# Earlier tile list and a longer ring of cell copies ahead of the first expert layer

**Trace summary.** One profiled execution on the slowest core, in us unless ns is written; L12 is line 12 of the kernel. 1 busy time (PEld: TensorE's weight loads), 2 busy tenths in 40 slices (PEclk: granted clock), 3 DMA queues, 4 the chain that ended last, 5 costly groups with the idle time before them and its releaser, 6 DMA issues.

```text
span 1013.1 us, 18703 instructions
## 1 busy us (share of the span) xinstructions
PE 953.2 (94%) x4754; PEld 620.4 (61%) x4755; DVE 562.0 (55%) x2431; ACT 398.9 (39%) x1256; POOL 360.9 (36%) x475
## 2 busy tenths in 40 slices
PE   8998999997988989879999999999999999999997
PEld 3457565554555555534444447888767767767764
DVE  5777758887558789763433442556733333333332
ACT  3643366656555576201111111222524344334332
POOL 3576015666772351113343340333312221211212
PEclk9995699999898999979999999999999999999999
DMA  7864923345236355447898746994745445545431
GB/s 259 262 249 120 343 63 85 94 141 131 56 58 203 128 166 173 147 168 198 196 213 200 183 102 216 351 387 168 222 99 119 102 95 114 115 85 112 100 70 38
DMA packets 82065, 160.35 MB, mean 158 GB/s; under 512 B 17479, under 2 KB 22743, under 8 KB 80464
## 3 DMA queue, kind: packets, MB, share of 16 engines
q1 hardware_dynamic: 45712, 95.39, 28.9%
q0 software_dynamic: 24832, 42.71, 20.5%
q10 hardware_dynamic: 11456, 21.51, 6.5%
HBM read 102.17 MB, written 69.00 MB: 169 GB/s over the span
## 4 chain that ended last, share of the span: by engine, by line
PE 68%; issue 12%; DVE 11%; DMA 4%; DVEq 2%; SPq 1%; ACT 1%; POOL 1%; ACTq 1%; POOLq 0%
PE ps L730 55%; PE ps L736 4%; PE ps L785 2%; DVE R L1662 2%; DVE R L1686 2%; PE ps L792 1%; PE ps L804 1%; PE ps L742 1%; DMA R<-m_buf 1%; DVE R L1651 1%; DMA R<-rows 1%; DMA R<-in_x_t 1%; PE ps L1018 1%; PE ps L827 1%; PE ps L1020 1%
## 5 line engine op out<-in xcount | busy, mean ns | idle before, releaser
L730 PE MATMUL ps<-R 128*128 128x128 f32 (+4 forms) x2768 | 680.1, 401 | 6.4 <-ACT R L1324 1.4
L730 PEld LDWEIGHTS ps<-R 128*128 128x128 f32 x2768 | 416.3, 192 | 219.5 <-issue 202.4
L704 POOL DMA_INDIRECT out_x<-R,tok_i x39 | 60.6, 1554 | 228.0 <-DVEq L2126 138.3
L1324 ACT ACTIVATE R<-ps,inv_f 128x128 f32<-128x128 f32 x156 | 44.5, 368 | 174.8 <-PE ps L730 159.3
L633 POOL DMA_INDIRECT rows<-R,slot_i x64 | 63.8, 997 | 132.8 <-ACT lg L1288 62.8
L704 POOL DMA_INDIRECT acc<-R,tok_i x39 | 60.6, 1555 | 113.4 <-DVE R L2037 110.3
L736 PE MATMUL ps<-ident,R 128*128 128x128 f32 x440 | 66.5, 282 | 20.1 <-issue 7.2
L1146 ACT ACTIVATE R<-R,nmx 128x384 f32<-128x384 f32 x128 | 78.0, 614 | 17.4 <-DVE nmx L1651 13.4
L736 PEld LDWEIGHTS ps<-ident,R 128*128 128x128 f32 x440 | 53.4, 145 | 48.1 <-issue 33.2
L1651 DVE CUSTOM_DVE_ANT_0 R<-ps,R,q_scale 128x384 f32<-128x384 f32 x128 | 76.1, 614 | 9.2 <-issue 9.2
L1316 ACT ACTIVATE R<-R 128x2048 f32 x39 | 74.6, 1913 | 2.1 <-issue 2.0
(11 more groups left out here) (330 smaller groups left out, 976.9 us busy)
## 6 DMA issues: line engine op xcount, KB each, us to landing
R<-rows SPq DMA_DIRECT2D x78, 258.0 KB, 5.3
R<-in_b SPq DMA_DIRECT2D x39, 256.0 KB
m_buf<-R SPq DMA_DIRECT2D x8, 1024.0 KB, 13.8
R<-m_buf SPq DMA_DIRECT2D x16, 512.0 KB, 4.3
R<-in_fc ACTq DMA_DIRECT2D x16, 512.0 KB
R<-acc SPq DMA_DIRECT2D x32, 256.0 KB
R<-in_fc ACTq DMA_DIRECT2D x8, 1024.0 KB
R<-in_x_t SPq DMA_DIRECT2D x4, 1024.0 KB, 9.0
```

The lines of the kernel that those rows point to most:

```text
L704: po.indirect_dma_start(out=sums[s], out_offset=bass.IndirectOffsetOnAxis(ap=tok_i[:, s:s + 1], axis=0), in_=rows[s], in_offset=None, boun ...
L730: m = pe.matmul(out, lhs(k), rhs(k), start=(k == 0 and first), stop=(k == KC - 1 and last))
```

**Timings so far.**

| what | value |
|---|---|
| median of three runs | 1013.71 us (1012.67 to 1015.25) |
| span of the profiled execution | 1013.1 us |
| TensorE busy | 953.2 us, 94% |
| VectorE busy | 562.0 us, 55% |
| half-adds on VectorE (line 1686) | 32, first 305.50 us, last 446.2 us |
| end of attention's last matmuls to the first expert matmul | about 423.5 to 449.6 us |

**Task.**

```python
a = attention(x)                              # window of 256 over cached blocks
logits = clip(a @ gate_w.T, -50, 50)
top_w, top_idx = top_k(logits, 2)
rw = softmax(top_w)
weighted = softmax(eaw) @ atoms * sigmoid(importance)        # 8 experts x 4096 cells
vals = einsum('tk,tks->ts', rw, weighted[top_idx])
out = a @ W.T + segment_sum((a[:, cols] * vals).T, rows, 512).T
x = x + out
```

**Change tried.**

- The first 8 of the 39 tiles get a list of their own (`early`, used until now in layer 1 alone) from the tokens of the batches placed by then. It is made in three parts, in slots of periods 5 and 6. `tiles` makes the list of the others in six steps, between the products of the first expert tiles. The fetch of the first tiles waits for the rows of four batches (`xs_e`), not for all.
- TensorE waits for the early list and `m_done` ahead of its first tile, and for `r_ok` ahead of the ninth. Its 17 `idle` calls there go away. The two last half projections go to other banks, and the count of the last batch comes behind the first tile.
- The table comes in 6 pieces at once, and later pieces into 8 places (4 of them in space of `m_w` that is written last). `ADDS` puts all 32 half-adds into periods 5 to 7 (6, 10 and 16); before it was 5, 5 and 10, then 5 behind the last period and 7 behind the tile list.
- The copies of x and of zeros into the sums of layer 0 go out behind periods 0 to 4, in five batches.

```diff
+ADDS = {5: (0, 0, 2, 2, 2), 6: (2, 2, 2, 2, 2), 7: (3, 3, 3, 3, 4)}
+PLACE = (0, 1, 2, 3, 4, 5, 4, 5, 6, 7, 4, 5, 6, 7, 4, 5)
-        stage = [words(R2, 10752 + 1024 * s, [1024]) for s in range(2)]
-        tail = [words(R2, 1024 * n, [1024]) for n in range(5)]
+        stage = ([words(R1, 8192 + 1024 * s, [1024]) for s in range(4)]
+                 + [words(R2, base, [1024]) for base in (10752, 11776, 0, 3072)])
+        def landed(m):
+            return mstage[PLACE[m]], 64 if m < 4 else 16 * PLACE[0:m + 1].count(PLACE[m])
...
# SyncE
-            fetch_of = {4: (0, 1), 5: (2, 3), 6: (4, 5, 6), 7: (7, 8, 9, 10)}
+            def next_m(*pieces):
+                for m in pieces:
+                    before = [n for n in range(m) if PLACE[n] == PLACE[m]]
+                    if before:
+                        sp.wait_ge(*added(before[-1]))
+                    fetch_m(m)
             for b in range(NB):
...
+                if b == 4:
+                    sp.wait_ge(S["mscat"], 16 * ST)
+                    next_m(*range(6))
+                if b == 6:
+                    next_m(6, 7)
+                    sp.wait_ge(S["s_dot"], 16 * (NB - 1))
+                    next_m(8, 9, 10, 11)
-                for c in (b, b + 1) if b == 6 else (b,) if b < 6 else ():
+                for c in {0: (0, 1), 1: (2,), 2: (3,), 3: (4, 5), 4: (6, 7)}.get(b, ()):
...
-            sp.wait_ge(S["s_dot"], 16 * NB)
-            for m in range(11, 16):
-                sp.dma_start(tail[m - 11], ...).then_inc(S["m_tail"], 16)
-            sp.wait_ge(S["r_ok"], 1)
+            sp.wait_ge(S["r_early"], 1)
             for t in (0, 2):
                 rows = rows_of(t)
-                sp.wait_ge(S["xs_sc"], 32 * NT)
+                sp.wait_ge(S["xs_e"], 64 * SEEN)
                 for s in BOTH:
                     fetch(rows[s], t + s, S4["l_in"][t + s])
-            zero_ends(sp, 1, range(NE // 2))
-            with sp.Fori(0, FP // 2 - 1) as h:
+            next_m(*range(12, 16))
+            for i in range(EARLY // 2 - 2):
+                rows0(i, 2 * (i % 2))
+            sp.wait_ge(S["r_ok"], 1)
+            sp.wait_ge(S["xs_sc"], 64 * (NB - SEEN))
+            with sp.Fori(EARLY // 4 - 1, FP // 2 - 1) as h:
...
# TensorE
-            pe.wait_ge(S["s_ot"], 2 * NB)
-            half("h1", 2).then_inc(S["e_in"], 1)
-            half("a1", 3).then_inc(S["e_in"], 1)
-            idle(2, 7)
-            count(at, NB)
-            idle(15, 7)
-            pe.wait_ge(S["r_ok"], 1)
-            pe.wait_ge(S["m_done"], 16)
-            for s in range(2):
-                turn_x0(0, 0, 0, s)
-            with pe.Fori(0, FP // 2) as h:
+            pe.wait_ge(bc, at["rt"])
+            turn_x0(0, 0, 0, 0)
+            pe.wait_ge(S["s_ot"], 2 * NB)
+            half("h1", 4).then_inc(S["e_in"], 1)
+            turn_x0(0, 0, 0, 1)
+            half("a1", 5).then_inc(S["e_in"], 1)
+            pe.wait_ge(S["r_early"], 1)
+            pe.wait_ge(S["m_done"], 16)
+            layer0(0, 0, BOTH, BOTH)           # the count of the last batch is in here
+            layer0(0, 1, BOTH, BOTH)
+            with pe.Fori(1, EARLY // 4) as h:
...
+            pe.wait_ge(S["r_ok"], 1)
+            with pe.Fori(EARLY // 4, FP // 2) as h:
...
# VectorE
             def between(B, n):
...
-                if B in (5, 6):
-                    next(adds, None)
-                if B == 7:
-                    next(adds, None)
-                    next(adds, None)
+                for _ in range(ADDS[B][n] if B in ADDS else 0):
+                    next(adds)
+                if B == 5 and n == 4:
+                    ve.wait_ge(S["mscat"], 16 * ST)
+                    next(begun)
+                if B == 6 and n in (2, 3):
+                    next(begun)
...
-            for _ in range(2):
-                next(adds, None)
             row_high(at, "h2", NT - 2, 0)
-            for _ in range(3):
-                next(adds, None)
             ve.wait_ge(S["e_in"], 1)
             TS(lg[:, 1, :], ps[:, 4, D // 2:DG - D // 2], 50.0, -50.0, ALU.min, ALU.max).then_inc(S["e_lg"], 1)
             for _ in choose(0):
                 pass
-            for _ in place0(at, NT - 2):
-                pass
-            ends()
-            for _ in tiles(0):
-                pass
-            for _ in adds:
-                pass
-            ve.wait_ge(S["xs_sc"], 32 * NT)
+            ve.wait_ge(S["xs_e"], 64 * SEEN)
...
             meta0(0, 0, BOTH)
+            listed = last_routing()            # place0, ends and tiles(0), step by step
+            for i in range(EARLY // 2 + 2):
+                layer0(i // 2, i % 2, BOTH, BOTH, listed)    # one step behind each product
```

More of the change, by code:

```diff
@@ L284, in program @@
         S = {}
-        for name in ("rope_d gain_d p0_dma table_d imp_d mask_d atoms_d w_kv w_q raw_dma consts zero_ok rope_in rope_r idx_ok idx_n eaw_in imp_s eaw_ok mark_in mark_ok "
+        for name in ("rope_d gain_d p0_dma table_d imp_d mask_d atoms_d w_kv w_q raw_dma consts zero_ok ve_open ac_open idx_ok idx_n eaw_ok "
                      "delta wgt_ok eqa cell_ok pre_w pre_c b1_p zdone r_end zrows mscat bk bc e_in e_lg e_row "
-                     "s_dot s_mx s_exp s_sc s_pt s_pe s_pv s_ot m_done att_w kv_mm kv_sq kv_nr rst step p1r p1o o_p1 qt_ps qt_sb kt_ps kt_sb q_ss q_nw q_rp xq "
-                     "r_sel r_slot r_ok q_ok l_f l_ex l_mt k_mt r_l r_lexp acc_z m_tail xs_sc x2_e x2_sc r_early w5 w1_ok b1_d fc1_d fc2_d c_rt c_rtc").split():
+                     "s_dot s_mx s_exp s_sc s_pt s_pe s_pv s_ot xs_e m_done att_w kv_mm kv_sq kv_nr rst step p1r p1o o_p1 qt_ps qt_sb kt_ps kt_sb q_ss q_nw q_rp xq "
+                     "r_sel r_slot r_ok q_ok l_f l_ex l_mt k_mt r_l r_lexp acc_z xs_sc x2_e x2_sc r_early w5 w1_ok b1_d fc1_d fc2_d c_rt c_rtc").split():
             S[name] = sem(name)
         S2 = {}
-        for name in ("mstage kvd kvc "
+        for name in ("kvd kvc "
                      "l_tx l_xt l_mm l_ye l_st k_in k_tx k_xt k_w k_m1 k_hg k_m2 k_ye k_yb k_st k_b2 "
@@ L294, in program @@
             S2[name] = sem2(name)
+        mstage = 4 * [sem("mstage_a")] + [sem(f"mstage_{i}") for i in range(4)]
         S4 = {name: [sem(f"{name}_{i}") for i in range(4)] for name in ("x_in", "p1k", "l_in")}
@@ L322, in program, with added, add_piece @@
         block = ctx.enter_context(nc.Block(no_gpsimd_drain=True))
+        def landed(m):
+            return mstage[PLACE[m]], 64 if m < 4 else 16 * PLACE[0:m + 1].count(PLACE[m])
+        def added(m):
+            return S["m_done"], m + 1
+        def add_piece(tensor_tensor, m, q):
+            k, x, e = KC - 1 - m // 4, P * (m % 4), slice(4 * q, 4 * q + 4)
+            return tensor_tensor(m_w[:, k, e, x:x + P], stage[PLACE[m]].rearrange("p (r e) -> p e r", e=NE)[:, e],
+                                 w0_t[:, k, x:x + P].unsqueeze(1).broadcast_to([P, 4, P]), ALU.add)
         def zero_ends(eng, n, experts):
@@ L411, in _ @@
             sp.dma_start(d["m_buf"][CELLS:CELLS + P, :], zero[:, 0:NE]).then_inc(S["zdone"], 16)
-            fetch_of = {4: (0, 1), 5: (2, 3), 6: (4, 5, 6), 7: (7, 8, 9, 10)}
-            for b in range(NB):
[L414 to L418, removed]
+            def next_m(*pieces):
[4 more added lines that the diff above has]
+                    fetch_m(m)
+            for b in range(NB):
                 if b + 2 < NB:
@@ L421, in _ @@
                     load_q(b + 2)
[L422 to L425, removed]
-                for c in (b, b + 1) if b == 6 else (b,) if b < 6 else ():
+                if b == 4:
[5 more added lines that the diff above has]
+                    next_m(8, 9, 10, 11)
+                if b < NB - 1:
+                    sp.wait_ge(S["s_pv"], 4 * b + 2)
+                for c in {0: (0, 1), 1: (2,), 2: (3,), 3: (4, 5), 4: (6, 7)}.get(b, ()):
                     sp.dma_start(a0[c], x0[c]).then_inc(S["acc_z"], 16)
@@ L470, in biases @@
                     sp.dma_start(b2_row[s], b2_v[bass.ds(e, 1), :].broadcast_to([P, D])).then_inc(S2["k_b2"][s], 16)
-            sp.wait_ge(S["r_ok"], 1)
+            sp.wait_ge(S["r_early"], 1)
             for t in (0, 2):
                 rows = rows_of(t)
-                sp.wait_ge(S["xs_sc"], 32 * NT)
+                sp.wait_ge(S["xs_e"], 64 * SEEN)
                 for s in BOTH:
                     fetch(rows[s], t + s, S4["l_in"][t + s])
-            zero_ends(sp, 1, range(NE // 2))
-            with sp.Fori(0, FP // 2 - 1) as h:
+            next_m(*range(12, 16))
[4 more added lines that the diff above has]
+            with sp.Fori(EARLY // 4 - 1, FP // 2 - 1) as h:
                 rows0(2 * h, 0)
                 rows0(2 * h + 1, 2)
+            zero_ends(sp, 1, range(NE // 2))
             sp.wait_ge(S["q_ok"], 1)
@@ L512, in _ @@
                 sp.dma_start(out_v[:, NT - 2 + s, :], x1[s]).then_inc(S2["c_st"][s], 16)
-            sp.wait_ge(S["r_early"], 1)
+            sp.wait_ge(S["r_early"], 2)
```

(129 more changed lines are left out.)

19 lines of the change are left out of this document (7 added, 12 removed).

**Outcome.** Change in run time: -0.81%.

| kernel | median | runs | against the kernel before |
|---|---|---|---|
| before | 1010.39 us (1008.18 to 1015.25) | 15 | |
| changed | 1002.36 us (998.52 to 1008.82) | 15 | 0.9919, 95% interval 0.9900 to 0.9939 |

The change made the kernel about 0.8% faster. The profiled execution has a span of 999.0 us, at the lower end of its runs, and that of before 1013.1 us, at the upper end of its own.

The account below looks back on a forecast made before the run. VectorE was taken to set the stretch between attention and the first expert tile, TensorE to bound what follows. -23 + 9 - 5 + 2 = -17 us from 1013.7 us gave 997 us, range 988 to 1005 us.

Parts of the forecast that it names:

- -23 us for the stretch: Between attention and first expert tile: of 26 us without useful TensorE work about 3 us stay, so some 23 us go.
- +9 us for longer periods: Periods 5 to 7: about 18 us more VectorE work against 20.4 us idle; half of it lengthens the periods, 9 us.
- -5 us for the first copied piece: Period 5: the 7.84 us wait shrinks by 5 us, as the first add comes two slots later; four copies land together.
- +2 us for routing between the tiles: Between the first expert tiles: the rest of the routing costs TensorE about 2 us, since a product leaves VectorE mostly idle.
- The way to the other side: Last four copies, each waiting for an earlier add, stall VectorE 7.84 us each, 31 us: about 1028 us; slower had chance 0.03.

**Why the prediction was right in direction, and the gain half as large.**

The forecast was 997 us, 17 us below the 1013.71 us of then; measured were 8 us (1010.39 to 1002.36 us, medians of 15 runs each). Its sum was -23 + 9 - 5 + 2. Two profiles of each kernel, one taken later, give its terms.

**The main cause of the gain: the list left the stretch between attention and the first expert tile.** With all half-adds inside the periods but choice, placing, list and last rows of all tiles again ahead of the first tile, the kernel ran at 1.0009 of the time before (0.9982 to 1.0035), with 18.6 us from the last logits to the first expert matmul; in the changed kernel these are about 2 us. That the adds moved into the periods gave nothing that the runs can tell: with the early list kept and the adds spread as before, the ratio was 0.9929 (0.9893 to 0.9966), against 0.9919 and 0.9933 for the changed kernel in two sets.

**-23 us for the stretch: held.** From the end of attention's last mixing (418.99 us before, 429.99 us after, by the ends of their rows) to the first expert matmul it was 30.6 us and is about 4.8 us, so 25.8 us went; in the second pair of profiles it was 27.7 us.

**+9 us for longer periods: too small.** Periods 6 and 7 grew by 7.0 and 4.3 us, 11.3 in all, and by 10.2 and 4.1 us in the second pair, where period 6 of the kernel before took 35.5 us and not 38.4. VectorE waits for 0.7 us in the 82 us from 340 to 422 us, so the two periods are as long as its work. With eleven half-adds (about 11.5 us) taken out of them they fell by 11.2 us, to 40.4 and 33.5 us: once its waits were used up, each add cost its own length. The additions to these two periods were these eleven half-adds and 4.7 us of listing, about 16 us, and VectorE's 10.0 us of idle time there (7.3 in the second profile) took up only 4.9 us of them (2.0). The forecast had counted 20.4 us of idle time and half of the work as free.

**-5 us for the first copied piece: this step failed.** It said that the wait of 7.84 us in period 5 would shrink by 5 us since the first add comes two slots later, with four copies landing together counted in. The wait shrank to 4.92 us, but the period did not get shorter: 43.9 us before, 44.2 us after, with its end at 338.0 and 337.7 us. The copies are issued 3.3 us later, and the first add stands behind four of them on one semaphore and starts 10.3 us after the first is issued, where it was 5.2 us. When each copy had a semaphore of its own, the add started 5.6 us after the issue, without idle time, and period 5 took 41.1 and 39.4 us. The kernel went from 0.9933 to 0.9871 of the time before, about 6 us; by the traces some 2 us of that lead were there before the first copy, and about 3.6 us are the wait. So most of the -5 us were there to be had; the shared wait took them. Behind it VectorE has hardly any wait left until attention ends (0.7 us from 340 to 422 us) in which the lost time could be made good.

The Trainium skill, in "DMA: Bandwidth & Descriptors", section "Why a DMA increments its semaphore by 16 and not by 1", says that the count of one semaphore shared by several copies in flight does not tell which of them has landed, and advises "One semaphore per in-flight slot, not one per stream." No run here waited for less than the full count; what the runs show is the price of doing so: the shared semaphore was waited for at 64, that is for all four copies, and this cost about 3.6 us by the traces.

**+2 us for routing between the tiles: layer 0 grew by 4 us, but not by the routing.** Layer 0 took 155.9 and 154.1 us in two profiles before and 158.8 and 159.1 us after, though before it began with a slow tile (5.67 and 4.42 us, not 3.6). The routing of the last batch ends on VectorE at 463.9 us, and TensorE waits for nothing in layer 0 until 474.8 us: the routing cost no wait that shows. Behind it TensorE waits for 5.4 us, where the two profiles before show 1.0 and 1.9 us in all of layer 0. Of these 1.8 us are for ScalarE, which issues four copies of zeros (4.64 us) that the change moved from the second pair of tiles, where TensorE waited 0.45 us, to the fifth. The other 3.6 us are for VectorE's copies of finished products, each of which comes late since VectorE has just waited 3.6 to 4.7 us for an accumulation to land. With the list made late, and so with no routing in layer 0, layer 0 took 157.2 us with 5.2 us of the same waits. From 450 to 590 us VectorE waits 61.6 us for accumulations, and it was 60.5 us before; why these waits now reach TensorE stays open.

Together, by the means of the two profiles each: -26.8 + 12.8 + 0.3 + 3.9 = -9.8 us. The spans agree: 999.0 and 1005.2 us after, 1013.1 and 1011.0 us before, 10 us between the means. The medians differ by 8.0 and 6.4 us. The 2 to 4 us between are not traced to a cause: runs of one kernel spread by 10 us, and in two profiles of the changed kernel the part of layer 1 behind its last count, whose work the change leaves as it was, took 295.9 and 299.4 us.

**The way to the other side did not come about.** It was that each of the last four copies, which wait for earlier adds, stalls VectorE by 7.84 us, for a time of 1028 us. VectorE waited for no copy in periods 6 and 7.

**What to carry to other kernels.**

When serial work stands between two stages bound by another engine, ask first which part of it can be known early; a list made from half the data and finished between the first products was worth more than moving the bulk work. Work that moved onto an engine which was busy for 84 to 92% of a period lengthened the period by 70 to 88% of its own length here, and by all of it once the engine's waits were used up; count it so, and not at half. And give every copy in flight a semaphore of its own: a wait for a batch is a wait for its last piece.

**What the runs showed of the hardware.**

A pause of TensorE cost twice. Where the adds stood behind attention and TensorE paused for 9.65 us, its granted clock was 0.53 in the first expert tile, near the lower of its two levels (1.2 and 2.4 GHz, that is 0.5 and 1.0), and the eight matmuls took 6.72 us; the next tile took 3.7 us at a granted clock of 1.00:

```profile
423.00:432.70 9.70, 0.06 (x1) 0.00 (x1) 8.93 (x24) 1.08 (x3) 0.00 (x0) 0.61 0.08 17
432.70:439.20 6.50, 6.50 (x8) 2.67 (x9) 0.31 (x2) 0.00 (x0) 0.00 (x0) 0.53 0.46 151
439.70:443.30 3.60, 3.60 (x13) 1.64 (x11) 2.28 (x14) 0.60 (x1) 1.97 (x2) 1.00 0.40 84
```

The Trainium skill, in "TensorE: Matmul & The Clock Gate", section "Part 1: The HAM clock gate", has the clock fall to half in idle time; the rows agree. The matmuls on the identity that the change removed filled only a part of that pause before: they ended at 440.2 us, TensorE then sat idle for 7.23 us, and the first tile took 5.67 us at a granted clock of 0.64. The changed kernel has no pause left there and needs none: its granted clock is 1.00 from 427.0 us to the end of its first tile.

The copies in the changed kernels were issued 1 to 5 us later than before (at 301.2 to 304.9 us in six profiles, against 300.3 and 299.8 us), as the chain of cell sums on GpSimd ended later (its last sum starts at 297.5 to 300.9 us, against 297.1 and 296.8 us). The copies into the sums of layer 0 now run beside that chain; whether they slow it was not tried.
